# A transformer layer over 64 small graphs: one graph's probabilities transposed through DRAM, attention's weighting and two bias additions at other places in the order

### Which function is being tuned?

```python
nx = _ln(x, ln1_g, ln1_b)
q = (nx @ wq + bq).reshape(b, s, H, HD).transpose(0, 2, 1, 3)
...
bias = jnp.where(adj_matrix > 0, 0.1 * edge_attr_matrix * adjf, -jnp.inf)[:, None]
scores = jnp.einsum('bhqd,bhkd->bhqk', q, k) / np.sqrt(HD) + bias
attn = jax.nn.softmax(scores, axis=-1)
out = jnp.einsum('bhqk,bhkd->bhqd', attn, v)
out = out.transpose(0, 2, 1, 3).reshape(b, s, d)
x1 = residual + (out @ wo + bo)
n2 = _ln(x1, ln2_g, ln2_b)
mlp = jax.nn.gelu(n2 @ w1 + b1, approximate=False) @ w2 + b2
return x1 + mlp
```

### What does the change do?

The first graph's second group of four heads now goes through DRAM as well, with a DRAM tensor and semaphores of its own; its transpose on PE and its copy on DVE are gone, and DVE's block transpose of it stands in the next slot, behind `nxF_low`. In the loop and the last slots the scores wait for half of the count of `d_probT` (the two copies that read `att`), no longer for the block transpose. PE's `weigh_values` moves from right behind the scores to behind parts 1 and 2 of the MLP's second half, and ACT's and DVE's operations on its result move with it, behind the first (ACT) and third (DVE) group of softmax. DVE's first score group waits until the block transpose has read `sneg`. On POOL the additions of `bo` and `b2` stand ahead of `scale_prob`, each one step later than before. In the prologue's last slot the same is done for the second group.

```diff
--- before.py
+++ after.py
@@ -83,7 +83,7 @@
         nx = sb("nx", [P, GG, D])
 
         nx_z = sb("nx_z", [P, DC, GG * 4, 32])
-        prob_dram = nc.dram_tensor("prob_dram", [P, 4 * P], F32, kind="Internal").ap()
+        prob_dram = [nc.dram_tensor(f"prob_dram{i}", [P, 4 * P], F32, kind="Internal").ap() for i in range(2)]
         nx_dram = nc.dram_tensor("nx_dram", [T, D], F32, kind="Internal").ap()
         sb("phase_nxT", [P, 16])
         nxT_hi = sb("nxT_hi", [P, DC, T], F32R)
@@ -141,7 +141,7 @@
         s_b1, d_b1 = sem("s_b1"), sem("d_b1")
 
         d_st1, d_mv1, p_ve1, p_rs1, d_nx = sem("d_st1"), sem("d_mv1"), sem("p_ve1"), sem("p_rs1"), sem("d_nx")
-        dma_po, dma_p = sem("dma_po"), sem("dma_p")
+        dma_po, dma_p = ([sem(f"{n}{i}") for i in range(2)] for n in ("dma_po", "dma_p"))
         dma_zo, dma_z, p_xm, p_nx, d_nxF = sem("dma_zo"), sem("dma_z"), sem("p_xm"), sem("p_nx"), sem("d_nxF")
         s_nxT, a_nxT, d_nxT = sem("s_nxT"), sem("a_nxT"), sem("d_nxT")
         s_qk, a_qk, s_v, d_v = sem("s_qk"), sem("a_qk"), sem("s_v"), sem("d_v")
@@ -236,18 +236,18 @@
                     sp.dma_start(nx_z[32 * b:32 * b + 32, :, :, :],
                                  nx_dram.rearrange("(a t) (k b d) -> b t k a d", t=32, b=4, d=32)[b]).then_inc(dma_z, 16)
 
-            def move_probs(g):
-                sp.wait_ge(p_prob, g + QUARTER)
+            def move_probs(g, q):
+                sp.wait_ge(p_prob, g + QUARTER * (q + 1))
                 sp.sem_inc(sp_alone, 1)
-                sp.dma_start(prob_dram, prob[:, 0, 0:4, :].rearrange("p h t -> p (h t)")).then_inc(dma_po, 16)
-
-            def take_probs(g):
-
-                sp.wait_ge(dma_po, 2 * (g - 3 * UNIT))
+                sp.dma_start(prob_dram[q], prob[:, 0, 4 * q:4 * q + 4, :].rearrange("p h t -> p (h t)")).then_inc(dma_po[q], 16)
+
+            def take_probs(g, q):
+
+                sp.wait_ge(dma_po[q], 2 * (g - (3 - q) * UNIT))
                 sp.sem_inc(sp_alone, 1)
                 for b in range(4):
-                    sp.dma_start(sneg[32 * b:32 * b + 32, 0, 0:4, :].rearrange("p h (a t) -> p h a t", t=32),
-                                 prob_dram.rearrange("(a q) (h b t) -> b q h a t", q=32, b=4, t=32)[b]).then_inc(dma_p, 16)
+                    sp.dma_start(sneg[32 * b:32 * b + 32, 0, 4 * q:4 * q + 4, :].rearrange("p h (a t) -> p h a t", t=32),
+                                 prob_dram[q].rearrange("(a q) (h b t) -> b q h a t", q=32, b=4, t=32)[b]).then_inc(dma_p[q], 16)
 
             def slot(g, par, has):
                 if has(2):
@@ -261,13 +261,15 @@
                     sp.sem_inc(sp_alone, 1)
                     load_adj(g + 2 * UNIT)
                 if has(0):
-                    move_probs(g)
+                    move_probs(g, 0)
+                    move_probs(g, 1)
                 if has(-1) and has(1):
                     sp.wait_ge(d_x1, g)
                     sp.sem_inc(sp_alone, 1)
                     load_x_res(g + UNIT, 1 - par)
                 if has(0):
-                    take_probs(g)
+                    take_probs(g, 0)
+                    take_probs(g, 1)
                 if has(-3):
                     sp.wait_ge(d_y, g - 2 * UNIT)
                     sp.sem_inc(sp_alone, 1)
@@ -299,7 +301,14 @@
             move_blocks(UNIT * (FIRST + 1))
             load_x(UNIT * (FIRST + 3), 1)
             take_blocks(UNIT * (FIRST + 1))
-            rest(UNIT * (FIRST - 1), 1, lambda k: True)
+            sp.wait_ge(d_bias, UNIT * (FIRST + 1))
+            load_adj(UNIT * (FIRST + 1))
+            move_probs(UNIT * (FIRST - 1), 1)
+            sp.wait_ge(d_x1, UNIT * (FIRST - 1))
+            load_x_res(UNIT * FIRST, 0)
+            take_probs(UNIT * (FIRST - 1), 1)
+            sp.wait_ge(d_y, UNIT * (FIRST - 3))
+            sp.dma_start(rows(outs, 0), y[0][:, :, :]).then_inc(dma_out[0], 16)
             pipeline(sp, slot)
             sp.wait_ge(dma_out[0], 8 * NP)
             sp.wait_ge(dma_out[1], 8 * NP)
@@ -359,15 +368,15 @@
 
                     pool.wait_ge(d_hlo, g - 3 * UNIT + 6)
                     ln1_apply(g + 2 * UNIT, par)
+                if has(-1):
+                    add_bo(before, 1 - par)
+                if has(-2):
+                    add_b2(g - 2 * UNIT, par)
                 if has(0):
                     scale_prob(g, 0)
                     scale_prob(g, 1)
                 if has(-1):
                     rstd2(before)
-                if has(0):
-                    add_bo(g, par)
-                if has(-1):
-                    add_b2(before, 1 - par)
                 if has(3):
                     rstd1(g + 3 * UNIT)
 
@@ -393,12 +402,10 @@
                 pool.wait_ge(s_nxT, 5 * UNIT)
                 ln1_apply(5 * UNIT, 1)
                 rstd2(1 * UNIT)
-                add_bo(3 * UNIT, 1)
                 add_b2(1 * UNIT, 1)
                 scale_prob(3 * UNIT, 0)
                 scale_prob(3 * UNIT, 1)
                 rstd1(6 * UNIT)
-                add_b2(2 * UNIT, 0)
                 rstd2(2 * UNIT)
 
             prologue()
@@ -436,10 +443,11 @@
                                                 nxT_lo[:, k, j * P:(j + 1) * P], "wv", k, k == 0, k == DC - 1)
                 mm.then_inc(s_v, UNIT)
 
-            def scores(g):
+            def scores(g, banks=0):
 
                 pe.wait_ge(a_qk, g + UNIT)
-                wait(pe, d_probT, g)
+
+                wait(pe, d_probT, g - banks)
                 for j in range(GG):
                     for hh in range(NH):
                         r0 = (hh % HC) * HD
@@ -450,21 +458,12 @@
                                               tile_position=(r0, 0))
                 mm.then_inc(s_score, UNIT)
 
-            def prob_transpose(g, j, half):
+            def prob_transpose(g, j, half, inc=QUARTER):
                 pe.wait_ge(p_prob, g + HALF * j + QUARTER * (half + 1))
                 for i in range(4):
                     mm = nc.tensor.transpose(att[:, 2 * j + half, i * P:(i + 1) * P], prob[:, j, 4 * half + i, :],
                                              ident[:, :])
-                mm.then_inc(s_probT, QUARTER)
-
-            def prob_transpose_second(g):
-
-                j, half = 0, 1
-                pe.wait_ge(p_prob, g + HALF)
-                for i in range(4):
-                    mm = nc.tensor.transpose(att[:, 2 * j + half, i * P:(i + 1) * P], prob[:, j, 4 * half + i, :],
-                                             ident[:, :])
-                mm.then_inc(s_probT, HALF)
+                mm.then_inc(s_probT, inc)
 
             def weigh_values(g, par, together=False):
                 pe.wait_ge(d_v, g + UNIT)
@@ -528,21 +527,22 @@
             def slot(g, par, has):
                 before, ahead, two_ago, three_ago = g - UNIT, g + UNIT, g - 2 * UNIT, g - 3 * UNIT
                 if has(0):
-                    scores(g)
-                if has(-1):
-                    if has(-3):
-
-                        pe.wait_ge(a_h, three_ago + 6)
-                    else:
-                        pe.wait_ge(d_x1, before)
-                    weigh_values(before, 1 - par, True)
+                    scores(g, HALF)
+                if has(-3):
+                    mlp_down(three_ago, 1)
                 if has(-2):
                     if has(-3):
                         pe.wait_ge(a_h, three_ago + 8)
                     n2_transpose(two_ago)
                 if has(-3):
-                    mlp_down(three_ago, 1)
                     mlp_down(three_ago, 2)
+                if has(-1):
+                    if has(-3):
+
+                        pe.wait_ge(a_h, three_ago + 6)
+                    else:
+                        pe.wait_ge(d_x1, before)
+                    weigh_values(before, 1 - par, True)
                 if has(1):
                     pe.wait_ge(d_nxT, ahead + UNIT)
                     project_qk(ahead, "wk", 1)
@@ -569,8 +569,8 @@
                     mlp_up(two_ago, 2, mix[:, :])
                 if has(0):
                     pe.wait_ge(d_v, (ahead if has(1) else g) + UNIT)
-                    prob_transpose_second(g)
-                    prob_transpose(g, 1, 0)
+
+                    prob_transpose(g, 1, 0, HALF + QUARTER)
                     prob_transpose(g, 1, 1)
                 if has(-2):
                     pe.wait_ge(a_h, two_ago + 2)
@@ -680,8 +680,8 @@
                 pe.wait_ge(d_v, 40)
                 prob_transpose(3 * UNIT, 0, 0)
                 mlp_up(1 * UNIT, 2, mix)
-                prob_transpose(3 * UNIT, 0, 1)
-                prob_transpose(3 * UNIT, 1, 0)
+
+                prob_transpose(3 * UNIT, 1, 0, HALF)
                 pe.wait_ge(a_h, 12)
                 prob_transpose(3 * UNIT, 1, 1)
                 mlp_up(1 * UNIT, 3, step[:, 0, :])
@@ -761,12 +761,14 @@
                     if has(0):
 
                         act.preload_act_table(ACT.Exp)
-                if has(-1):
-                    oT_high(before)
```

(59 more changed lines are left out.)

### Where does the old version spend its time?

How to read it: one execution, slowest core, us unless ns; L and a number is a source line. 1 busy time by engine, 2 the same in 40 slices (tenths; PEclk the granted TensorE clock), 3 DMA queues, 4 the chain that set the end, 5 groups by cost and what they waited for, 6 DMA issues and landing times.

```text
span 714.2 us, 22213 instructions
## 1 busy us (share of the span) xinstructions
PE 688.7 (96%) x7280; PEld 669.8 (94%) x7280; DVE 606.4 (85%) x2135; ACT 490.7 (69%) x1575; POOL 335.8 (47%) x382
## 2 busy tenths in 40 slices
PE   8999999999999999999999999999999999999998
PEld 7889989989899898999989899898999989999997
DVE  6999988899888988878899787988888988888874
ACT  4886857777576876758777577775768677667731
POOL 2364545434546345545445555345554445544410
PEclk9999999999999999999999999999999999999999
DMA  9112244323344332344323344232443323342100
GB/s 294 40 39 58 56 106 112 93 69 93 75 110 110 82 94 68 86 110 108 86 65 100 81 110 110 71 83 72 105 110 91 87 75 93 83 98 61 42 20 29
DMA packets 165074, 62.07 MB, mean 87 GB/s; under 512 B 119344, under 2 KB 161072, under 8 KB 165040
## 3 DMA queue, kind: packets, MB, share of 16 engines
q1 hardware_dynamic: 163952, 60.59, 33.0%
q10 hardware_dynamic: 1088, 1.05, 0.5%
HBM read 38.81 MB, written 22.81 MB: 86 GB/s over the span
## 4 chain that ended last, share of the span: by engine, by line
PE 72%; DVE 11%; DMA 6%; issue 4%; SPq 3%; POOL 2%; DVEq 0%; ACT 0%; POOLq 0%; ACTq 0%
PE step L171 23%; PE mlp L176 19%; PE mix L176 6%; PE att L176 5%; PE mix L171 5%; PE att L447 4%; PE mix L476 4%; DVE probT L925 3%; PE att L456 3%; DMA sneg<-prob_dram 2%; PE step L492 2%; DMA prob_dram<-prob 2%; SPq L249 1%; SPq L236 1%; DVE probT L920 1%
## 5 line engine op out<-in xcount | busy, mean ns | idle before, releaser
L343 POOL TENSOR_TENSOR prob<-prob,rinv 128x512 f32<-128x512 f32 x128 | 130.6, 1042 | 186.5 <-DVE rinv L916 186.3
L749 ACT ACTIVATE prob<-sneg,mneg 128x128 f32<-128x128 f32 x512 | 198.6, 390 | 5.4 <-DVE mneg L909 2.2
L741 ACT ACTIVATE h<-step,bias_col 128x256 f32<-128x256 f32 x192 | 79.1, 473 | 108.3 <-DVE h_lo L846 74.6
L176 PE MATMUL mlp<-w_lo,h_hi 128*128 128x256 f32 x512 | 146.0, 285 | 0.1
L176 PE MATMUL mlp<-w_hi,h_lo 128*128 128x256 f32 x512 | 143.0, 279 | 0.0
L176 PE MATMUL mlp<-w_hi,h_hi 128*128 128x256 f32 x512 | 142.8, 279 | 0.0
L909 DVE CUSTOM_DVE_ANT_0 sneg<-att,edge_bias 128x128 f32<-128x128 f32 x512 | 114.6, 286 | 0.3 <-issue 0.2
L846 DVE TENSOR_TENSOR h_lo<-h,h_hi 128x512 fp32r<-128x512 f32 x128 | 100.8, 788 | 12.8
L171 PE MATMUL step<-n2T_hi,w_lo 128*128 128x256 f32 x384 | 110.2, 287 | 0.0
L171 PE MATMUL step<-n2T_hi,w_hi 128*128 128x256 f32 x384 | 107.3, 279 | 0.0
L171 PE MATMUL step<-n2T_lo,w_hi 128*128 128x256 f32 x384 | 107.2, 279 | 0.0
(11 more groups left out here) (124 smaller groups left out, 1920.0 us busy)
## 6 DMA issues: line engine op xcount, KB each, us to landing
x_in<-in_x_dram SPq DMA_DIRECT2D x32, 256.0 KB, 2.8
x_res<-in_x_dram SPq DMA_DIRECT2D x32, 256.0 KB, 2.7
out_dram<-y SPq DMA_DIRECT2D x32, 256.0 KB, 2.4
prob_dram<-prob SPq DMA_DIRECT2D x28, 256.0 KB, 2.4
sneg<-prob_dram SPq DMA_DIRECT2D x112, 64.0 KB, 2.7
nx_dram<-nx SPq DMA_DIRECT2D x27, 256.0 KB, 2.2
nx_z<-nx_dram SPq DMA_DIRECT2D x108, 64.0 KB, 2.6
adj_in<-in_adj_dram SPq DMA_DIRECT2D x32, 128.0 KB, 2.4
```

Of the source, the lines that this page charges most:

```text
L176: mm = nc.tensor.matmul(psum, l, r[:, k, :], start=first and t == 0, stop=last and t == 2, skip_group_check=skip)
L343: pool.tensor_tensor(prob[:, j, heads, :], prob[:, j, heads, :], rinv[:, j, heads].unsqueeze(2).to_broadcast([P, 4, P]), ALU.mult).then_in ...
L741: act.activation(h[:, cc % 2, i, :], bank[:, i * T:(i + 1) * T], ACT.Gelu, bias=bias_col[:, 3 * DC + c:3 * DC + c + 1]).then_inc(a_h, 1)
L749: e = act.activation(prob[:, j, hh, :], sneg[:, j, hh, :], ACT.Exp, bias=mneg[:, j, hh:hh + 1], scale=-1.0, accum_out=lsum[:, j, hh:hh + 1])
```

### How fast was the old version?

| what | value |
|---|---|
| median of 3 runs | 716.76 us (716.36 to 717.13) |
| the profiled execution's own time | 715.95 us |
| its span in the trace | 714.2 us |
| PE busy | 688.7 us (96%) |
| DVE busy | 606.4 us (85%) |
| ACT busy | 490.7 us (69%) |
| POOL busy | 335.8 us (47%) |
| share of the 16 DMA engines taken by the main queue | 33.0% |

### What did the forecast say?

The prediction took TensorE to bound the loop, with matmuls back to back apart from its wait ahead of the scores. Its sum was 716.8 - 28.1 + 14 = 702.7 us; it predicted 702.5 us, 80% range 694 to 713.

### Faster or slower?

New time over old: 1.0061, so slower.

The changed kernel took 721.17 us (median of 4 runs, 721.01 to 721.58) against 716.94 us of the kernel before: a ratio of 1.0061, 95% interval 1.0043 to 1.0078. It is slower, where 702.5 us was forecast. The profiled executions have spans of 719.2 and 714.2 us, 5.0 us apart. One of the ten executions of the variant with the last steps in the old order, further down, ran at a granted clock of 0.56 and took 1114.76 us; it is left out.

The account below looks back on a forecast made before the run.

Parts of the forecast that it names:

- The 28.1 us that were to be removed: On TensorE: the 15.8 us wait ahead of the scores and 12.3 us of transposes, removed in all.
- Step 1: TensorE's wait ahead of the scores in every second slot goes, with GpSimd's additions moved: most of 15.8 us removed.
- strongest rival: Moved additions stretch an h_lo 0.9 us every slot, blocks land late, slot grows 0.3 us: 724 us; slower 0.15.
- Step 2: Four transposes taken off TensorE in each of 28 slots, 0.44 us a slot: 12.3 us removed.
- Step 3: Ahead of the MLP second half's later part, h_lo's 0.85 us margin becomes a wait: 0.5 us a slot, 14 us.

### Why was the prediction wrong?

**The main cause.** 702.5 us was forecast, 14 us less than before, and 721.2 us was measured, 4 us more. The 28.1 us that were to be removed did go, but three costs stood in the sum at nothing: the additions at their new place (9 us, removed when they are cut to 8 of 256 columns), the drain, the part behind the last scores (6.3 us, removed when the last steps get their old order back), and the shorter pieces of TensorE's list (0.28 us in a slot without waits, about 8 us over 28 slots). The one cost that was booked, a wait for h_lo, was put too high (14 us, measured about 8).

**The outcome in one sum.** The loop was to gain, and gained almost nothing; then the drain lost 6.3 us. Two slots of the loop, before 43.13 us and after 42.85, worked out from starts of TensorE's groups:

```
the wait ahead of the scores                                   -1.38 us
four transposes less in each slot                              -0.87
longer parts 1 and 2, keys' and queries' products (pieces)     +0.65
n2's transposes to part 2: wait for h_lo in every second slot  +0.64
V product, part 3, up-projection start late                    +0.68
sum                                                            -0.28 (measured -0.28)
```

Over the loop that is 2.85 us faster. The entry into the loop is 1.57 us slower, the end from the last scores on 54.3 us instead of 48.0. Sum: 5.05 us slower, the measured difference of the profiled executions. With the last two steps and the last slots put back into the old order, and the loop left as changed, the kernel took 715.3 us, 0.12% under the kernel before instead of 0.61% over it: the drain's loss alone decides the sign. So does that of the additions: with them cut to 8 columns, and the drain as changed, the kernel took 711.95 us, 0.70% under the kernel before. The kernel before with nothing but the additions moved took 713.6 us, with two slots of the loop at 42.66 us; so the rest of the change, the second group through DRAM and the new order, made it 7.4 us slower (1.0061 against 0.9958) and gained nothing in the loop either.

**Step 1, the wait ahead of the scores would go (15.8 us): right for the wait, wrong for its worth.** The change's waits ahead of the scores are gone. But the prediction's sum has no price for the additions' new place. It isn't free. With nothing but the additions moved, the kernel took 713.6 us, a gain of 0.42%, about 3 us, where 15.8 us were booked. In that kernel GpSimd still runs its two additions beside VectorE's h_hi and h_lo, which make the high and the low part of the hidden activations h; in the changed kernel beside an h_hi in every slot. Now this is in the score stage, where VectorE's list feeds ScalarE's exponentials. In the changed kernel, GpSimd first and VectorE behind it:

```profile
411.56 1.28 POOL L339 TENSOR_TENSOR x_res<-x_res,bo_row 128x512 f32<-128x512 f32 x1
412.80 1.29 POOL L345 TENSOR_TENSOR x_b<-x,rows_in 128x512 f32<-128x512 f32 x1
```

```profile
413.40 0.97 DVE L962 CAST h_hi<-h 128x512 fp32r<-128x512 f32 x1
414.48 0.69 DVE L848 TENSOR_TENSOR h_lo<-h,h_hi 128x512 fp32r<-128x512 f32 x1
```

The cast takes 0.42 us when nothing runs beside it. Here it ends 0.28 us after the addition does. The stretched operation delays all behind it in program order. The chain of waits in the next slot of the changed kernel shows the way on (start us, us):

```profile
434.35 1.16 DVE h_hi L962
...
435.60 0.55 DVE h_lo L848
...
437.48 1.35 ACT prob L749 x7
438.83 0.72 ACT kT L733 x2
439.55 0.73 ACT qT L727 x2
...
440.32 3.06 PE step L171 x24
```

The stretched cast, the last score groups, the last exponentials, then keys and queries on ScalarE, and TensorE's up-projection, which needs the bank that the queries are read from. With the additions cut to 8 of 256 columns (the output then lacks the rest of them) this hold is gone (part 3 at 1.40 us again) and the kernel takes 1.3% less. So the additions cost the changed kernel about 9 us. The prediction's strongest rival was a stretched operation in every slot and late blocks from DRAM, each slot 0.3 us longer, 724 us in all; slower had a chance of 0.15. The stretch came, on h_hi (0.97 to 1.15 us instead of 0.42) and not on h_lo, but two slots became 0.28 us shorter and not 0.6 longer. That 721.2 us lies near the rival's 724 is luck: neither the drain nor the price of shorter pieces stands in the rival.

**Step 2, four transposes less, 0.44 us a slot: right, and more than half is paid back.** Slots without any listed wait took 20.86 us before, and 20.70 us in the changed kernel with cut-down additions: 0.16 us less, not 0.44. The changed order breaks TensorE's list into more pieces: scores, part 1, transposes, part 2, weighting, projections, where scores, weighting and transposes stood together. Parts 1 and 2 took 3.11 us instead of 2.89, and the keys' and queries' products behind the weighting 2.91 instead of 2.80. The prediction had taken 12 matmuls as 1.4 us wherever they stand. The traces split the price in two. A first dense matmul behind a break is followed after 0.20 to 0.23 us instead of 0.12; this is so behind the tiled scores and weighting, behind untiled transposes, and behind a wait. And tiled matmuls start 0.20 us after the last dense one, untiled transposes 0.12 us after it. Part 2, behind transposes and ahead of the weighting, pays both: 1.40 + 0.10 + 0.09 = 1.59 us. The Trainium skill's "TensorEngine Tiling (Array Packing)", Key Properties, says that a change of tiling mode drains TensorE. The scores and the weighting are the tiled matmuls here, and the trace agrees for the 0.09 us ahead of them; the 0.10 us at the start of a dense piece is no matter of the mode, for it also stands behind transposes in the same mode.

**Step 3, the margin of h_lo ahead of part 2 becomes a wait: right, size off.** A dense half of the MLP was to wait for VectorE's h_lo, as the earlier start and one more block transpose used up its 0.85 us of slack. It was put at 0.5 us in every slot, 14 us in all. It came as 0.64 us in every second slot, about 8 us. What was missing beside it is the second way by which n2's transposes act: behind part 1 they come later, and ScalarE, which handles them ahead of softmax, stood waiting for them 17.3 us between 125 and 600 us. In the kernel before, with only these transposes put between parts 1 and 2, the time rose by 0.89%, although no work was added; 0.18 us in a slot was the wait for late queries. In the changed kernel this way only adds to the stretched cast: with the additions cut down, ScalarE waits for the transposes as long (18.1 us), and TensorE doesn't wait for the queries.

**Step 4, not in the prediction at all: the drain.** The sum counted slots as if all were alike. In the last slots there is no next step, so neither keys' and queries' nor values' products stand between the weighting and the output projection. The change also put the weighting behind parts 1 and 2, the pieces that had covered its way. The chain of waits of the changed kernel near its end:

```profile
679.37 2.73 DMA sneg<-prob_dram
...
683.31 0.70 DVE h_lo L848
...
684.06 1.67 PE mlp L176 x12
685.73 1.05 PE mix L475 x32
...
686.86 0.59 ACT oT_hi L755
...
687.55 0.70 DVE oT_lo L848
...
688.29 1.67 PE mix L176 x12
...
699.78 0.45 PE step L491 x4
...
700.31 0.59 ACT n2T_hi L722
...
702.12 0.70 DVE h_lo L848
...
702.87 1.67 PE mlp L176 x12
```

It reads: the second set of blocks comes back from DRAM, VectorE in order holds h_lo behind it, part 2 waits, then the weighting, then 1.55 us in which TensorE has nothing while ScalarE and VectorE make the high and low parts. Later the same with n2's transposes, behind which only parts 2 and 3 are left. The kernel before had, in the same place, transposes first and the three parts behind them in one run:

```profile
694.72 0.44 PE step L492 x4
695.16 4.33 PE mlp L176 x36
```

Measured from start to start, the time in the changed kernel beyond the groups' usual one is 1.6 us ahead of each of the two output projections, 0.6, 1.1 and 1.1 us at h_lo, and 1.6 us behind the last transposes; in the kernel before it is 0.2 us at an output projection and 0.8 us at a weighting. The second set of blocks is also late because SyncE issues the transfers one by one, eight now instead of four; the chain above runs back through these issues, the last of which is followed by the 2.73 us of transfer (changed kernel first, then before):

```profile
674.69 5.32 SPq L249 DMA_DIRECT2D sneg<-prob_dram  x8
```

```profile
673.98 2.60 SPq L249 DMA_DIRECT2D sneg<-prob_dram  x4
```

Moving only TensorE's weighting forward in these slots gained 0.12%, which is within the intervals: the order of the other two engines and the late blocks held it as well.

**Left open.** The entry into the loop lost 1.57 us. From the first scores to those of step 6 it is 111.9 us in the changed kernel and 110.4 before; with the additions cut to 8 columns it is 110.4 us again, which points at them. But it is 110.9 us in the kernel with the old last steps, whose entry is the changed one, so its size differs between executions. How the drain's 6.3 us divide between the late blocks and the order of the three engines is not separated, for the two were put back together. And the changed kernel was not run with the additions in their old place.

### What carries over to other kernels?

An operation moved to where its own engine idles isn't free if it slows another engine there: look at what the neighbour does in that window, and at how much slack the neighbour's list has, before the gain is booked. Where all engines run in program order, a reordering acts through every engine that waits for the moved piece, and also in the first and last slots, where the work that hides its latency is missing: sum those apart. And a time per matmul read from a long run is too low for short pieces, so count a price for each piece that an order adds.

### What did the runs show of the hardware?

Beside a GpSimd addition of 1.3 to 1.5 us, VectorE's cast of 512 elements a partition took 0.94 to 1.15 us in the kernels before and after, and 1.50 us with only the additions moved, instead of 0.42; its subtraction, where one was hit, took 1.59 to 1.60 us instead of 0.69. The addition, 1.28 us at least, took at most 1.49 us in these three kernels. In the timelines the end of the VectorE operation lies about one undisturbed duration, or less, behind the end of GpSimd's, as if it did its work only then: in the kernel before, the addition ended at 402.97, 402.97 + 0.69 = 403.66, and the subtraction ended at 403.52. The Trainium skill's "SBUF — State Buffer", section "Who interferes with whom", says that only the port pair which VectorE and GpSimd share causes contention, that it is an exclusive lock, and that a VectorE instruction with two inputs in SBUF contends with a GpSimd instruction that reads SBUF. The subtraction has two such inputs, and the 0.9 us that it lost beside the addition fit that. Casts the page counts among the operations that can take both ports, and then contend; which ports this cast used no trace here shows.

In the changed kernel, a run of 12 dense matmuls takes 1.40 us within a longer run, 1.52 behind the scores, and 1.59 between n2's transposes and the weighting. Two prices explain this: about 0.10 us at the first dense matmul behind any break, whether tiled, untiled or a wait, and 0.09 us where tiled matmuls follow dense ones. None of this appears as a wait, and TensorE counts as busy: its busy time rose from 688.7 to 695.2 us with 116 matmuls less. A busy share of 97% was no measure of work done.
